# Mamba sublayer: softplus chunk by chunk beside the delta projection, the last gate behind it, and one combined output weight

## What was changed

In the input stage, TensorE makes seven groups from H, then accumulates x_dbl chunk by chunk as each chunk of u comes, then the four delta chunks, and only then the eighth group (the last gate). ScalarE takes Exp right behind Abs and Relu of each delta chunk, and the last gate's Silu comes behind the logarithms. The addition of Relu and correction goes from GpSimd to VectorE. In the first half, behind the last gate, TensorE also turns the first output weight and multiplies it with the second into w_both, with two copies on ScalarE. The output stage multiplies the gated y by w_both directly, tile by tile in four PSUM buffers, and GpSimd adds the bias, loaded as 128 equal rows, to X.

```diff
@@ -2418,8 +2418,8 @@
         pick = top.sb("pick", [DBL, STATE, P], F32R)
         w_out = top.sb("w_out", [P, CH, D])
         w_fc2 = top.sb("w_fc2", [P, KT, D])
-        b_fc2 = top.sb("b_fc2", [1, D])
-        ones = top.sb("ones", [1, P])
+        b_fc2 = top.sb("b_fc2", [P, D])
+        w_both = top.sb("w_both", [P, CH, D])
...
@@ -2430,20 +2430,17 @@
...
                 for to, name in loads:
-                    act.dma_start(to, A[name]).then_inc(loaded, 16)
...
@@ -2468,14 +2465,18 @@
                 gate = sp.sb("gate", [P, CH, N])
                 x_dbl = sp.sb("x_dbl", [DBL, N])
                 x_parts = sp.sb("x_parts", [DBL, 2, N], F32R)
-                mamba_inputs(nc, (w_in, w_x, w_dt, taps, cols), H, half, u, dt, dtu, gate, x_dbl, x_parts, INNER, CONV, RANK, DBL, CH, N)
+                mamba_inputs(nc, (w_in, w_x, w_dt, taps, cols), H, half, u, dt, dtu, gate, x_dbl, x_parts, INNER, CONV, RANK, DBL, CH, N,
+                             ident, w_out, w_fc2, w_both)
                 mamba_scan(nc, half, ident, decay, diag, u, dt, dtu, gate, x_dbl, x_parts, pick, STATE, RANK, DBL, CH, N, NQ)
-                mamba_output(nc, half, X, gate, w_out, w_fc2, b_fc2, ones, CH, N)
-
-
-def mamba_inputs(nc, weights, H, half, u, dt, dtu, gate, x_dbl, x_parts, INNER, CONV, RANK, DBL, CH, N):
+                mamba_output(nc, half, X, gate, w_both, b_fc2, CH, N)
+
+
+def mamba_inputs(nc, weights, H, half, u, dt, dtu, gate, x_dbl, x_parts, INNER, CONV, RANK, DBL, CH, N, ident, w_out, w_fc2, w_both):
 
     BS = 512
+    X_DBL = 2 * CH - 1
+    STEPS = 2 * CH
+    LAST_GATE = 3 * CH
     with Space(nc, f"mamba{half}_in") as sp:
         w_in, w_x, w_dt, taps, cols = weights
         one = sp.sb("one", [P, 1])
@@ -2483,10 +2484,13 @@
         e = sp.sb("e", [P, CH, N])
         conv = e
         lg = sp.sb("lg", [P, CH, N])
+        w_turned = w_out[:, :, :].rearrange("p c d -> p (c d)").rearrange("p (k n) -> p k n", k=KT)
         ps = [sp.ps(f"ps{k}", [P, N]) for k in range(4)]
-        one_set, made, taken, tap_step, conv_ready, u_ready, exp_ready, log_ready, acc, step, x_high, dt_ready, acc_pool, rest_ready, rest_added = (
+        (one_set, made, taken, tap_step, conv_ready, u_ready, exp_ready, log_ready, acc, step, x_high, dt_ready, acc_pool,
+         rest_ready, rest_added, out_turned, out_copied, both_made, both_copied) = (
             sp.sem(n) for n in ("one_set", "made", "taken", "tap_step", "conv_ready", "u_ready", "exp_ready",
-                                "log_ready", "acc", "step", "x_high", "dt_ready", "acc_pool", "rest_ready", "rest_added"))
+                                "log_ready", "acc", "step", "x_high", "dt_ready", "acc_pool", "rest_ready", "rest_added",
+                                "out_turned", "out_copied", "both_made", "both_copied"))
         with sp.block() as block:
 
             @block.gpsimd
@@ -2494,35 +2498,52 @@
                 nc.gpsimd.memset(one[:, :], 1.0).then_inc(one_set, 1)
                 pool.wait_ge(x_high, 1)
                 nc.gpsimd.tensor_tensor(x_parts[:, 1, :], x_dbl[:, :], x_parts[:, 0, :], ALU.subtract).then_inc(acc_pool, 1)
-                for c in range(CH):
-                    pool.wait_ge(rest_ready, c + 1)
-                    nc.gpsimd.tensor_tensor(xc[:, c, :], dt[:, c, :], xc[:, c, :], ALU.add).then_inc(rest_added, 1)
 
             @block.tensor
             def _(pe):
-                for g in range(3 * CH + 1):
-                    if g >= 4:
-                        pe.wait_ge(taken, g - 3)
-                    if g == 2 * CH:
-                        pe.wait_ge(u_ready, CH)
-                    if g == 2 * CH + 1:
-                        pe.wait_ge(taken, 2 * CH + 1)
+                def from_h(g, to):
                     for n in range(N // BS):
                         cut = slice(n * BS, (n + 1) * BS)
-                        if g < 2 * CH:
-                            for c in range(KT):
-                                last = nc.tensor.matmul(ps[g % 4][:, cut], w_in[:, c, g * P:(g + 1) * P],
-                                                        H[:, c, half * N + n * BS:half * N + (n + 1) * BS],
-                                                        start=(c == 0), stop=(c == KT - 1))
-                        elif g == 2 * CH:
-                            for c in range(CH):
-                                last = nc.tensor.matmul(ps[g % 4][0:DBL, cut], w_x[:, c, :], u[:, c, cut],
-                                                        start=(c == 0), stop=(c == CH - 1))
-                        else:
-                            m = g - 2 * CH - 1
-                            last = nc.tensor.matmul(ps[g % 4][:, cut], w_dt[:, m * P:(m + 1) * P], x_dbl[0:RANK, cut],
-                                                    start=True, stop=True)
+                        for c in range(KT):
+                            last = nc.tensor.matmul(to[:, cut], w_in[:, c, g * P:(g + 1) * P],
+                                                    H[:, c, half * N + n * BS:half * N + (n + 1) * BS],
+                                                    start=(c == 0), stop=(c == KT - 1))
                     last.then_inc(made, 1)
+
+                for k in range(X_DBL):
+                    if k >= 4:
+                        pe.wait_ge(taken, k - 3)
+                    from_h(k, ps[k % 4])
+                pe.wait_ge(taken, X_DBL - 3)
+                for c in range(CH):
+                    pe.wait_ge(u_ready, c + 1)
+                    for n in range(N // BS):
+                        cut = slice(n * BS, (n + 1) * BS)
+                        last = nc.tensor.matmul(ps[X_DBL % 4][0:DBL, cut], w_x[:, c, :], u[:, c, cut],
+                                                start=(c == 0), stop=(c == CH - 1))
+                last.then_inc(made, 1)
+                pe.wait_ge(taken, X_DBL + 1)
+                for m in range(CH):
+                    for n in range(N // BS):
+                        cut = slice(n * BS, (n + 1) * BS)
+                        last = nc.tensor.matmul(ps[(STEPS + m) % 4][:, cut], w_dt[:, m * P:(m + 1) * P], x_dbl[0:RANK, cut],
+                                                start=True, stop=True)
+                    last.then_inc(made, 1)
+                pe.wait_ge(taken, STEPS + 1)
+                from_h(2 * CH - 1, ps[LAST_GATE % 4])
+                if half == 0:
+                    pe.wait_ge(taken, STEPS + 2)
+                    for k in range(KT):
+                        for c in range(CH):
+                            last = nc.tensor.transpose(ps[(STEPS + 1) % 4][:, (k * CH + c) * P:(k * CH + c + 1) * P],
+                                                       w_out[:, c, k * P:(k + 1) * P], ident[:, :])
+                    last.then_inc(out_turned, 1)
+                    pe.wait_ge(out_copied, 1)
+                    for c in range(CH):
+                        for k in range(KT):
+                            last = nc.tensor.matmul(ps[(STEPS + 2) % 4][:, c * D:(c + 1) * D], w_turned[:, k, c * P:(c + 1) * P],
+                                                    w_fc2[:, k, :], start=(k == 0), stop=(k == KT - 1))
+                    last.then_inc(both_made, 1)
 
             @block.scalar
             def _(act):
@@ -2530,27 +2551,40 @@
                 for g in range(CH):
                     act.wait_ge(made, g + 1)
                     nc.scalar.copy(xc[:, g, :], ps[g % 4][:, :]).then_inc(taken, 1)
-                for g in range(CH, 2 * CH):
-                    act.wait_ge(made, g + 1)
-                    nc.scalar.activation(gate[:, g - CH, :], ps[g % 4][:, :], ACT.Silu).then_inc(taken, 1)
-                    c = g - CH
+
+                def take_gate(c, to):
+                    nc.scalar.activation(gate[:, c, :], to[:, :], ACT.Silu).then_inc(taken, 1)
+
+                def take_u(c):
                     act.wait_ge(conv_ready, c + 1)
                     nc.scalar.activation(u[:, c, :], conv[:, c, :], ACT.Silu, bias=cols[:, 0, c:c + 1]).then_inc(u_ready, 1)
-                act.wait_ge(made, 2 * CH + 1)
-                nc.scalar.copy(x_dbl[:, :], ps[2 * CH % 4][0:DBL, :]).then_inc(taken, 1)
-                act.wait_ge(taken, 2 * CH + 1)
+
+                for c in range(CH):
+                    if c < CH - 1:
+                        act.wait_ge(made, CH + c + 1)
+                        take_gate(c, ps[(CH + c) % 4])
+                    take_u(c)
+                act.wait_ge(made, X_DBL + 1)
+                nc.scalar.copy(x_dbl[:, :], ps[X_DBL % 4][0:DBL, :]).then_inc(taken, 1)
+                act.wait_ge(taken, X_DBL + 1)
                 nc.scalar.copy(x_parts[:, 0, :], x_dbl[:, :]).then_inc(x_high, 1)
                 for c in range(CH):
-                    g = 2 * CH + 1 + c
-                    act.wait_ge(made, g + 1)
-                    nc.scalar.activation(lg[:, c, :], ps[g % 4][:, :], ACT.Abs, bias=cols[:, 1, c:c + 1]).then_inc(acc, 1)
```

(70 more changed lines are left out.)

## The computation

```python
h = x @ fc1_w.T + fc1_b
xz = h @ in_proj_w.T
xc, z = jnp.split(xz, 2, axis=-1)                 # 512 channels each
xp = jnp.pad(xc, ((0, 0), (d_conv - 1, 0), (0, 0)))
u = sum((xp[:, w:w + L, :] * conv_w[:, w] for w in range(d_conv))) + conv_b
u = jax.nn.silu(u)
x_dbl = u @ x_proj_w.T                            # 16 + 16 + 16 rows
dt_low, Bm, Cm = jnp.split(x_dbl, [dt_rank, dt_rank + d_state], axis=-1)
dt = jax.nn.softplus(dt_low @ dt_proj_w.T + dt_proj_b)
...
y = jnp.swapaxes(ys, 0, 1) + u * D                # ys: the scan over 32 steps
y = y * jax.nn.silu(z)
out = y @ out_proj_w.T
return out @ fc2_w.T + fc2_b
```

## The kernel as it stood

| what | value |
|---|---|
| time, median of 3 runs | 3344.36 us (3337.41 to 3345.31) |
| the profiled execution | 3346.91 us, span 3345.1 us |
| PE busy | 2829.7 us (85%) |
| DVE busy | 2013.9 us (60%) |
| ACT busy | 1683.3 us (50%) |
| POOL busy | 1263.0 us (38%) |
| mean granted TensorE clock | 0.927 |

### One profiled run, no edit

One profiled execution on the slowest core, in us unless ns is written; L12 is line 12 of the kernel. 1 busy time (PEld: TensorE's weight loads), 2 busy tenths in 40 slices (PEclk: granted clock), 3 DMA queues, 4 the chain that ended last, 5 costly groups with the idle time before them and its releaser, 6 DMA issues. The chain is left out here.

```text
span 3345.1 us, 63106 instructions
## 1 busy us (share of the span) xinstructions
PE 2829.7 (85%) x20167; PEld 2264.0 (68%) x20167; DVE 2013.9 (60%) x4200; ACT 1683.3 (50%) x3874; POOL 1263.0 (38%) x1245
## 2 busy tenths in 40 slices
PE   5999996740899998499999999997688958887998
PEld 4888885630566666378787777785267627756887
DVE  3666665649233332576676676764488558855776
ACT  3777774420222222266666666664467447743332
POOL 2444443002433332444544454531177418731110
PEclk8999998855899999699999999998789979998999
DMA  1111110000666664321212111110000000000000
GB/s 60 35 37 38 35 38 13 3 27 15 189 202 196 198 199 147 130 60 51 62 51 58 56 52 57 56 44 28 0 1 1 1 0 1 1 1 26 24 24 32
DMA packets 114934, 187.87 MB, mean 56 GB/s; under 512 B 21299, under 2 KB 75893, under 8 KB 114181
## 3 DMA queue, kind: packets, MB, share of 16 engines
q1 hardware_dynamic: 95474, 129.27, 12.3%
q0 software_dynamic: 15360, 48.25, 5.3%
q10 hardware_dynamic: 3986, 8.83, 0.7%
HBM read 147.53 MB, written 38.70 MB: 56 GB/s over the span
## 5 line engine op out<-in xcount | busy, mean ns | idle before, releaser
L2640 POOL TENSOR_TENSOR mamba_scan_inp<-mamba_dtu,mamba_scan_b_all 128x512 f32<-128x512 f32 x256 | 320.1, 1275 | 103.7 <-ACT mamba_scan_b_all L2657 50.3
L2765 DVE TENSOR_TENSOR_SCAN mamba_scan_h<-mamba_scan_dec,mamba_scan_inp 128x512 f32<-128x512 f32 x256 | 298.3, 1208 | 30.0 <-ACT mamba_scan_dec L2664 27.1
L711 POOL DMA_INDIRECT chosen_rows<-table,top_slots x192 | 182.2, 949 | 283.6 <-DVE chosen_y L821 233.6
L1873 PE MATMUL cross_ps_s<-cross_kv_t,cross_q_keys 128*128 128x290 f32 x1536 | 254.3, 307 | 22.4 <-ACT cross_kv_t L2055 16.8
L1873 PEld LDWEIGHTS cross_ps_s<-cross_kv_t,cross_q_keys 128*128 128x128 f32 x1536 | 222.7, 191 | 54.6 <-issue 23.4
L1318 POOL TENSOR_TENSOR cross_in_probs<-cross_in_probs,cross_in_row 128x514 f32<-128x514 f32 x128 | 133.9, 1046 | 264.2 <-DVE cross_in_row L1535 264.2
L2079 ACT ACTIVATE cross_probs<-cross_ps_s,cross_row 128x289 f32<-128x289 f32 x256 | 128.6, 503 | 189.9 <-DVE cross_row L2274 189.7
L1907 PE MATMUL cross_ps_z<-cross_probs_t,cross_kv 128*128 128x512 f32 x768 | 219.7, 408 | 1.1
L2664 ACT ACTIVATE mamba_scan_dec<-mamba_dt,mamba_decay 128x496 f32<-128x496 f32 x256 | 173.2, 679 | 80.0 <-DVE mamba_scan_h L2765 80.0
L361 PE MATMUL moe_experts_pair<-moe_experts_x,moe_experts_wgu 128*128 128x512 f32 x816 | 200.0, 394 | 15.6 <-POOL moe_experts_wd L337 15.6
L821 DVE TENSOR_SCALAR chosen_y<-chosen_ps_y,chosen_rows 128x256 f32<-128x256 f32 x192 | 81.1, 478 | 208.8 <-PE chosen_ps_y L751 208.8
(11 more groups left out here) (333 smaller groups left out, 6909.6 us busy)
## 6 DMA issues: line engine op xcount, KB each, us to landing
chosen_wgu<-in_L_ffn_up SPq DMA_DIRECT2D x64, 384.0 KB, 3.7
y_rows<-chosen_y SPq DMA_DIRECT2D x64, 384.0 KB, 2.4
cross_in_ctx_t<-in_ctx_t SPq DMA_DIRECT2D x64, 257.0 KB, 2.7
cross_raw<-in_ctx SPq DMA_DIRECT2D x64, 256.0 KB, 2.8
cross_kv_tail<-tail_parts SPq DMA_DIRECT2D x64, 99.0 KB
chosen_wd<-in_L_ffn_down SPq DMA_DIRECT2D x64, 96.0 KB
tail_parts<-cross_latent_parts SPq DMA_DIRECT2D x48, 128.0 KB
moe_experts_wgu<-in_L_ffn_up SPq DMA_DIRECT2D x17, 256.0 KB, 2.6
```

What stands on the lines that cost most here:

```text
L711: nc.gpsimd.indirect_dma_start(rows[e % 4][:, r, :], None, table[:, :], bass.IndirectOffsetOnAxis(ap=slots[:, e, r:r + 1], axis=0)).then_i ...
L1873: last = nc.tensor.matmul(ps_s[:, g % 2, 0:COLS], q_keys[a][:, c, s4, g * P:(g + 1) * P], kv_t[s2][b][:, c, :], start=(c == 0 and a + b == 0),
L2640: nc.gpsimd.tensor_tensor(inp[c][:, :], dtu[:, c, q * NQ:(q + 1) * NQ], b_all[s][:, :], ALU.mult).then_inc(fed, 1)
L2765: v.tensor_tensor_scan(h[s][c][:, :], dec[c % 2][:, :], inp[c][:, :], 0.0, ALU.mult, ALU.add).then_inc(scanned, 1)
```

## Timing with the edit

New time over old: 0.9832, so faster.

The changed kernel takes 3287.03 us (median of 4 runs, 3281.36 to 3288.63) against 3343.26 us beside it (4 runs, 3337.41 to 3345.31): a ratio of 0.9832, 95% interval 0.9814 to 0.9849, 56 us less. Five further runs, timed later on another chip, took 3283.18 us against 3345.67 beside them, 0.9815 (0.9801 to 0.9828), 62.5 us less. The forecast was 3291 us, with 3277 to 3306 as the range.

A forecast was written before the change was run, and what follows sets the result against it. The prediction took hand-offs between engines in the Mamba sublayer's two input and two output stages as the bound. Savings of 2 x 17 + 2 x 10 = 54 us, minus about 1, gave 3291 us, range 3277 to 3306.

The forecast's parts named there:

- Head of the input stage: Start of each input stage: one group moved behind the delta projection and u projected without the 2.24 us wait, about 6 us.
- Delta section: Input stage, end of the projection of u to end of dtu: 30 us in place of 40.6, 11 less per half.
- the ScalarE price: Delta path: ScalarE's four chunks of Abs, Relu and Exp at about 1.1 us per operation, 13 us.
- First half: First input stage: the 17 us gain per half, minus about 1 us for the weight product.
- The weight product: End of first input stage: about 24 small PE operations and two copies may end last, costing about 1, up to 3 us.
- Output stage: Each output stage: 64 matmuls of 256 columns at 0.27 to 0.28 us, about 17.5 us; 10 us less per half, bias hidden.
- The scan: Between input and output stages: keeps its instructions and its pace, so no change in time.
- The sum: Whole kernel: 2 x 17 + 2 x 10 = 54 us less, minus about 1 for the weight product: 3291 us.
- The rival that could have made it slower: Input stages: table loads at Abs/Relu-Exp switches, 18 us in all; with slow output stages 3344 us; chance of slower 0.02.
- The rival's other half: Both output stages run at half clock, 17.5 us more each; with the table loads 53 us; chance of slower 0.02.

## Afterwards

### Why the prediction was right, and where its terms were off

**The main cause.** The kernel became 56 us faster (3287.0 against 3343.3 us) because the Mamba sublayer's stages around the scan got shorter, the input stages by less waiting between engines and the output stages by fewer and cheaper matmuls: the two input stages by 19.0 and 17.0 us, the two output stages by 13.4 us each. With the old output stage put back alone, the two took 28.2 and 29.2 us again in place of 14.8 and 15.8, and the kernel 3316.6 us (the kernel before beside it took 4.5 us more than in the first timing).

**Head of the input stage: forecast 6 us per half, right.** One of TensorE's eight groups from H moved behind the delta projection (27.70 to 24.27 us in the second half, 3.4) and the 2.24 us wait for the last chunk of u went, 5.7 us together. With both undone the second input stage was 5.7 us longer (5.6 in another pair of traces) and the first 6.6 and 6.9; timed side by side, the kernel was 12.0 us slower.

**Delta section: forecast 11 us per half, measured 11.3, with another engine setting the pace.** From the end of the projection of u to the end of dtu (delta times u) the second half took 40.6 us, and takes 29.3 (forecast: 30). With all four Exp behind the last Relu, the second input stage was 9.3 us longer, all of it the later start of VectorE; with the addition back on GpSimd it was 3.6 us longer. So the order of ScalarE is the larger part, the contention of VectorE and GpSimd the smaller; the prediction did not split them. It took ScalarE to set the pace, at 3.3 us a chunk with VectorE's last three operations behind it. In fact VectorE did, at 3.13 us against ScalarE's 2.94, from the first Exp on. That the sum was off by only 0.7 us is in part luck: the ScalarE price was too high (3.3 against 2.94), and the path that it stood for was not the one that ended last.

A subtraction of two SBUF operands on VectorE took 1.22 us alone and 3.26 us when it began inside an addition on GpSimd. The Trainium skill, page "SBUF — State Buffer", section "Who interferes with whom", says that such an instruction contends with a GpSimd instruction that reads SBUF, and that the port pair the two share is an exclusive lock. The trace agrees: 3.26 us are about what was left of GpSimd's 2.73 us when it began, 2.2, and its own 1.2.

**First half: forecast about 16 us, measured 19.0.** The weight product, forecast at about 1 us, ended 1.1 us behind dtu; without it (and with the old output stage) the first input stage was 0.5 us shorter. Most of the difference is in the kernel before: its delta projection ran in a stretch with a granted clock of 0.57 (the lower level of 1.2 GHz for most of it), so the last Relu began 13.6 us after the first product, against 11.0 in the second half. The clock (third value from the end) and the two operations, in the kernel before:

```profile
2390.00:2403.00 13.00, 12.58 (x16) 4.53 (x16) 0.00 (x0) 7.64 (x9) 2.33 (x1) 0.57 0.00 0
2390.35 12.58 PE L2523 MATMUL mamba_in_ps<-mamba_x_dbl,mamba_w_dt 16*128 16x512 f32 x16 [1.19 <-ACT mamba_x_dbl L2540]
2403.98 1.11 ACT L2547 ACTIVATE mamba_dt<-mamba_in_ps,mamba_cols 128x1024 f32<-128x1024 f32 x1
```

In the changed kernel a chunk waits for VectorE, and both halves take 28.2 us from the first delta product to the end of dtu, with granted clocks of 0.66 and 0.64 while the delta products ran. In another execution the sixteen products of the second half took 12.3 us at a clock of 0.57, and the section still 28.3. So interleaving took nearly all of the slow clock off the path (where the products took 13.0 us, with all eight groups first, it was 29.0). The prediction had priced the first half by the second.

**Output stage: forecast 10 us per half, measured 13.4. This is the term that was most mis-sized.** The forecast took 0.27 to 0.28 us for a product of 256 columns, from four products that took 1.13 us between one-row bias products. Those four bore the cost of the change of shape between one row and 128. Without the bias product 32 of them took 7.07 us, 0.22 each, with everything else as before, and in the changed kernel 64 take 14.05, 0.22 each; 17.5 us were forecast for the 64, 3.4 too many. So of the 13.4 us per stage about 6.6 are the bias matmul and its two changes of shape, and the rest, 6.8, the joined weights, one multiplication in place of two (by difference; no run had them alone).

The Trainium skill, page "TensorEngine Tiling (Array Packing)", section "Key Properties", says that changing the tiling mode drains the engine. That would fit the 0.19 us at each change between one row and 128; the trace shows the exposed weight load, and not the mode that the engine was in.

**The scan: forecast unchanged, and 3.5 us longer in the trace (435.6 against 432.1).** Its code is the same. Most of the difference sits in the second half (218.5 against 215.8 us), with a lower clock in two short stretches. Granted clock (the third value from the end) at the same distance from the scan's start, of the kernel before and then of the changed one:

```profile
2755.10:2765.10 10.00, 7.74 (x38) 5.94 (x38) 4.98 (x7) 5.38 (x8) 6.37 (x6) 0.73 0.00 1
2875.10:2885.10 10.00, 9.47 (x74) 8.75 (x73) 7.98 (x9) 7.40 (x13) 9.75 (x8) 0.93 0.01 2
```

```profile
2706.94:2716.94 10.00, 8.76 (x37) 7.30 (x38) 3.79 (x5) 4.48 (x7) 5.14 (x5) 0.57 0.00 1
2826.94:2836.94 10.00, 9.18 (x56) 8.14 (x55) 6.82 (x7) 6.62 (x12) 8.99 (x8) 0.77 0.01 3
```

How much of it is a price of the change stays open. The changed kernel in another execution had 432.6 us for the two scans, so most of it comes and goes between executions; and the kernel before with only its bias moved had 434.0, so a long scan does not need the new input stage. But the second scan took 217.4 us or more in both traces of the changed kernel and 215.8 in the one of the kernel before and in both with all eight groups first; with all four Exp late and the last gate in its new place it took 216.2. No run separates the order of the input stage from the clock of the execution.

**The sum.** The forecast was 34 + 20 - 1 = 53 us; the stages gave 62.7, the scans took back 3.5 in that trace and the rest of the kernel 0.6, which is the 58.6 us between the two spans. So it is partly luck that 3291 us came so near to 3287.0: the stages gave 9.7 us more than forecast, and the longer scans hid a third of it. In the second timing the changed kernel was 62.5 us faster than the kernel beside it (3283.2 against 3345.7 us).

The rival that could have made it slower, table loads at each switch between Relu and Exp, did not come: one load of 1.28 us serves the four chunks, with Abs and Relu between them. The Trainium skill, page "ScalarE: Activation LUTs", section "Table sets: the hidden batching unit", says that abs and relu lie in every table set, and the trace agrees. The kernel before had shown half of it: its Abs and Relu came behind Silu with no load between. The rival's other half did not come either: the output stages ran at full clock (granted clock 1.00 in both).

### What to carry to other kernels

Price a matmul from a stretch of its own kind: four products between products of another shape read 0.28 us each and were worth 0.22. Where several functions follow one another over chunks and a second engine has a longer chain behind the first, hand it each chunk at once: in this kernel that was worth 7.7 to 9.3 us per stage, more than freeing the second engine of contention (2.7 to 3.6). And when the gain is near the spread between executions, compare two variants on the same chip and read the stage as well as the total.

### What the runs showed of the hardware that was not expected

A one-input operation on VectorE (128x1024, f32) that takes 0.69 us alone took 1.98 us when it began inside GpSimd's addition, and ended 0.5 us after it: not only the two-input operations wait. A one-row bias matmul of 256 columns (two products in the trace) between matmuls of 128 rows cost 0.82 us per tile (1.69 against 0.87), of which only 0.43 are its two products at 0.216 us.
